# Attention and mixture-of-experts layer on eight cores: expert weights gathered as f32, no bf16 copy in memory, expert outputs added in two passes

## The chip, the cores and the metric

One Trainium2 chip, one program on all eight cores. Each core has its own tokens and needs nothing from the others. The time is device microseconds of the slowest core. "Before" is the kernel without the change.

## What is computed

The input x is (2, 8192, 1024) in f32. One pre-norm layer: causal attention with a combined query-key matrix and a combined value-output matrix, then a mixture of 16 experts (4 per token, taken from the 2 best of 4 groups) plus a shared expert.

```python
h = x + attn(layernorm(x))         # scores = xn @ qk @ xn.T / 32, causal, softmax
                                   # attn   = softmax(scores) @ xn @ ov
t = layernorm(h)
# gate: softmax over 16 logits; 2 of 4 groups by their maximum; 4 experts in them
h1 = einsum('td,edi->tei', t, w1)  # w1, w3: (16, 1024, 512)
h3 = einsum('td,edi->tei', t, w3)
y  = einsum('tei,eid,te->td', silu(h1) * h3, w2, c)   # w2: (16, 512, 1024)
z  = silu(t @ ws1) * (t @ ws3) @ ws2                  # shared, 1024 wide
out = h + y + z
```

## The kernel before, in words

Each core owns 16 blocks ("slots") of 128 tokens of one sequence, every fourth block, and reads the whole sequence as keys. Every engine has its own in-order program; semaphores tie them together. The order of TensorE's work is written out in `tensor_order`, and other engines follow the same step numbers.

**Attention** runs as 72 jobs (`JOBS`: a panel of 1024 keys times a slot), one job per step; `NSTEP` steps in all, with probability turns and value products one and two steps behind. `FIN[m]` is the step after which slot m is finished: from there on it is normalised, multiplied by `ov` (`fov`), the residual is added (`way_out`, L774), the result is stored to `out` (`out_d[m]`, L570), normalised again, split into a high and a low bf16 part (`HI`, `LO`), turned, and its 16 logits are formed (L1288). `HI` is stored as a row of `xr_d` (L573), from which the expert stage gathers. The input rows come through three staging buffers `STG`, loaded by SyncE's hardware queue (`sync`, `LOADS`); the residual rows use the same three buffers.

During attention GpSimd's queue also converts the weights: 32 transfers memory to memory, `wb13<-w13_img` (L539, `convert`), turn w1 and w3 of all experts from f32 to a bf16 copy `wb13`. All stores of `out` and `xr_d` before the experts, and the f32 to bf16 loads of `ov` and of the shared expert (`SHW13` at step 67, L566; `SHW2`) go through this same GpSimd queue (q0, software). SyncE has q1 (hardware).

**Shared expert, first half** (slots 0 to 7). Eight of its sixteen up pieces (`sup`, L1303, 16 matmuls of 512 columns each) are put in steps 74 to 81, beside the end of the last slots (`FILL0`); the other eight follow, beside the routing on VectorE. Then eight down pieces (`sdown`, L1317) go through the one PSUM tile `PB` and a two-deep buffer `ZB`, and each result is added to `out` in memory by an accumulating transfer on GpSimd's queue (`zadd`, L618).

**Routing** on VectorE: softmax, top groups and experts, the place of each token in its expert's list, the list of tokens per tile (`tokens(k)`, `TOKI`), the weight row per tile (`WIX`).

**Experts**: 79 tiles of 128 tokens, in four interleaved streams (`tile_of`), so that four expert sets are in SBUF. Per tile: rows gathered from `xr_d` (`rows`, three buffers `XIN`, L613), turned by TensorE, evacuated by VectorE to `XT`; 64 matmuls (`up`, L1360); silu and product; 8 matmuls (`down`, L1377); result stored to `ys_d`. `weights13(i)` (L595) and `weights2(i)` (L604) are issued for each tile, but where a tile has the same expert as the one before it in its stream, the indices lie out of bounds and nothing is moved. W13 is gathered as bf16 from `wb13` (16 KB a partition), W2 as f32 from `w2_img` and cast on the way.

**End**: `out` is read back slot by slot (`FA`, L520), four gathers from `ys_d` per slot (`GB`, L658, 64 in all, 512 KB each) are weighted and added on VectorE (L997), and `out` is stored (L523). TensorE meanwhile does the second half of the shared expert (`ZE`, added at L1003).

Of the kernel before, what the change touches and what calls it, by code (L numbers as in the profile page):

```python
# [32 lines left out]
W2_CAST = True  # L33


def tile_of(i):
    return STREAM[i % NSTR] + i // NSTR
# [4 lines left out]
for _name, _n in (("i16", 16), ("j16", 16), ("it", NTILE), ("same", NTILE), ("p", 1), ("lt4", 16), ("lt16", 256),  # L42
                  ("m128", 16)):
    TAB[_name] = (_at, _n)
    _at += _n
# [15 lines left out]
FIN = [14, 16, 23, 25, 33, 35, 45, 47, 55, 57, 64, 66, 69, 71, 73, 75]  # L61
# [16 lines left out]
LOADS = sorted(LN + [("res", m, FIN[m] + 3) for m in range(NSLOT)], key=lambda e: e[2])  # L78
LOADI = {(what, k): n for n, (what, k, s) in enumerate(LOADS)}
KEYS_BY_STEP = {}  # L80
for _what, _k, _s in LN:
    if _what == "key" and _s >= 0:
        KEYS_BY_STEP.setdefault(_s, []).append(_k)


# [4 lines left out]
FILL0 = 74  # L90
# [21 lines left out]

def tensor_order():
# [3 lines left out]
    for s in range(NSTEP):  # L117
# [74 lines left out]
def build_program():  # L192
# [13 lines left out]
    wb13 = nc.dram_tensor("wb13", [NW, 8192], BF16).ap()  # L206
    wb2 = None if W2_CAST else nc.dram_tensor("wb2", [NW, 4096], BF16).ap()
    xr_d = nc.dram_tensor("xr_d", [NT, D], BF16).ap()
    ys_d = nc.dram_tensor("ys_d", [NROW, D], F32).ap()
    w2_src = w2_img if W2_CAST else wb2  # L210

    with contextlib.ExitStack() as stk:
# [44 lines left out]
        POSI = at("POSI", o + 4288, TOPK * NSLOT, I32)  # L257
        GW4 = at("GW4", o + 4544, TOPK * NSLOT, F32)
# [38 lines left out]
        TOKF = at("TOKF", A_OV + 15232, 80, F32)  # L297
        LA = at("LA", A_ACC + 24 * KB, 2 * 2048, BF16)
# [3 lines left out]
        GB = at("GB", A_ACC, 8 * D, F32)  # L302
        FA = at("FA", A_KV, 4 * D, F32)
# [12 lines left out]
        def stg(what, k):  # L316
            n = LOADI[(what, k)] % 3
            return STG[:, n * D:(n + 1) * D]

# [23 lines left out]
        def lane(m):  # L343
            return 1 if m in (12, 13) else 0
# [36 lines left out]
        xr_out, cv_done = sem("xr_out"), sem("cv_done")  # L381
        x2_one = [sem("x2_one0"), sem("x2_one1")]
# [8 lines left out]
        l_ab, l_mm, l_ev = sem("l_ab"), sem("l_mm"), sem("l_ev")  # L391
        x_in = [sem(f"x_in{i}") for i in range(3)]
# [73 lines left out]

        def sil(n):
            return SIL[:, (n % 2) * 512:(n % 2) * 512 + 512]
# [4 lines left out]
        def xin(i):  # L473
            return XIN[:, (i % 3) * D:(i % 3 + 1) * D]

        def gb(n):
            return GB[:, (n % 8) * D:(n % 8 + 1) * D]
# [15 lines left out]
        def sync(s):  # L493
            w = Once(s)
            s.dma_start(GWF[:, :], gwt_img).then_inc(gw_in, 16)
            for n, (what, k, step) in enumerate(LOADS):
                if n >= 3:
                    was, wk, _ = LOADS[n - 3]
                    if was == "res":
                        w.wait_ge(f_add, wk + 1)  # L500
                    else:
                        w.wait_ge(ln_norm, LNI[(was, wk)] + 1)
                src = x_seq[k * 128:(k + 1) * 128, :] if what == "key" else x_own[k]
                s.dma_start(stg(what, k), src).then_inc(stg_in[n % 3], 16)
            w.wait_ge(f_mm, NSLOT)
            s.dma_start(TABS[:, :], tabs).then_inc(tab_in, 16)
            for i in range(NTILE):
                j = tile_of(i)
                w.wait_ge(y_ev0, i + 1)
                w.wait_ge(y_ev1, i + 1)  # L510
                s.dma_start(ys_d[j * 128:(j + 1) * 128, :], two(YS, i, D)).then_inc(y_out[i % 2], 16)
# [3 lines left out]
            w.wait_ge(h3_mm, NTILE)  # L515
            for m in range(NSLOT + 3):
                if m < NSLOT:
                    if m >= 4:
                        w.wait_ge(fb_out[m % 4], 16 * (m // 4))
                    s.dma_start(fa(m), out_d[m]).then_inc(fb_in[m % 4], 16)  # L520
                if m >= 3:
                    w.wait_ge(fa_add, n_adds(m - 3))
                    s.dma_start(out_d[m - 3], fa(m - 3)).then_inc(fb_out[(m - 3) % 4], 16)  # L523
            for h in range(4):
                w.wait_ge(fb_out[h], 16 * NSLOT // 4)

# [1032 lines left out]
```

## Time and profile before

| | us |
|---|---|
| median of three runs (1723.67 to 1747.19) | 1725.07 |
| the profiled execution, its own time | 1719.7 |
| its span, slowest core (core 6) | 1717.7 |
| the eight cores' spans | 1691.4 to 1717.7 |

Core 6 is the one read. Busy in its span: TensorE 1378.2 us (80%), VectorE 762.2 (44%), ScalarE 593.3 (35%), GpSimd 360.7 (21%). In views by stretch, "PEclk" is the granted TensorE clock (1.00 is 2.4 GHz, 0.50 is 1.2 GHz), "DMA share" the mean busy share of the 16 DMA engines, GB/s what they wrote. A cast transfer is counted with its bf16 bytes. In a line of waits the figures are the total in us, how often, and the longest. TensorE's per-tile rhythm in the expert stage without any wait is 5.75 us.

### The profile page before, as it was taken

The page shows a single profiled execution, that of the slowest core. Times are in us where ns is not written, and L with a number is a line of the kernel's source. Part 1 is how long each engine was busy: PE and PEld are TensorE (multiplying, and loading weights), DVE is VectorE, ACT ScalarE, POOL GpSimd, SP SyncE. Part 2 cuts the span into 40 slices and gives each one's busy share as a digit, 9 for nine tenths or more (in the row PEclk, how much of TensorE's full clock was granted, in tenths as well). Part 3 has the DMA queues.
Part 4 walks back from the last instruction along what each step waited for, and adds up shares of the span by engine and source line. Part 5 has one row for each costly group of instructions (what it writes and reads, how often), then busy time and mean ns, then how long its engine had stood idle before and what let it go on. Part 6 is the DMA issues. An engine that isn't in the chain of part 4 may idle for free.

```text
span 1717.7 us, 31600 instructions; the slowest of 8 cores (1691.4 to 1717.7 us)
## 1 busy us (share of the span) xinstructions
PE 1378.2 (80%) x11840; PEld 851.4 (50%) x11840; DVE 762.2 (44%) x1239; ACT 593.3 (35%) x985; POOL 360.7 (21%) x398
## 2 busy tenths in 40 slices
PE   3799999999999898857784168898898898888850
PEld 1344445455455444433332057777677777673320
DVE  4544346565556666533463112332232333225566
ACT  3655445555465767534311011111111111111110
POOL 1000000000000000000001223444433444325442
PEclk9999999999999999979896589999999999989975
DMA  7565768777666675533205759697676767758998
GB/s 164 147 110 111 125 99 163 124 136 125 130 131 152 135 178 130 115 108 90 52 1 147 141 172 258 185 285 229 184 207 186 185 199 208 197 142 269 327 314 300
DMA packets 80181, 286.05 MB, mean 167 GB/s; under 512 B 25056, under 2 KB 25568, under 8 KB 70432
## 3 DMA queue, kind: packets, MB, share of 16 engines
q0 software_dynamic: 49936, 175.19, 48.4%
q1 hardware_dynamic: 30096, 108.85, 18.4%
q8 instruction: 96, 1.57, 0.4%
q14 instruction: 53, 0.43, 0.1%
HBM read 533.22 MB, written 100.14 MB: 369 GB/s over the span
## 4 chain that ended last, share of the span: by engine, by line
PE 54%; DMA 27%; DVE 7%; issue 6%; ACT 3%; POOL 2%; DVEq 0%; SPq 0%; ACTq 0%; POOLq 0%
PE S L1246 12%; PE S L1360 12%; DMA XIN<-xr_d,TOKI 11%; PE PB L1262 10%; PE T L1216 5%; DMA out<-FA 5%; PE PB L1377 4%; PE S L1303 3%; DMA out<-ZB 3%; PE S L1228 3%; PE S L1274 2%; DMA out<-ACC 2%; DMA STG<-x_own 2%; DMA GB<-ys_d,POSI 2%; DMA STG<-x_seq 1%
## 5 line engine op out<-in xcount | busy, mean ns | idle before, releaser
L1360 PE MATMUL S<-XT,W 128*128 128x128 bf16 x5056 | 314.9, 226 | 0.6 <-DVE XT L957 0.6
L1360 PEld LDWEIGHTS S<-XT,W 128*128 128x128 bf16 x5056 | 305.8, 102 | 1.0 <-issue 0.7
L1246 PE MATMUL S<-K,Q 128*128 128x512 bf16 x1088 | 256.9, 390 | 12.4 <-DVE ACC L774 8.3
L1262 PE MATMUL PB<-V,PTS 128*128 128x512 bf16 x1088 | 246.6, 379 | 0.0
L1246 PEld LDWEIGHTS S<-K,Q 128*128 128x128 bf16 x1088 | 107.0, 100 | 144.0 <-issue 30.4
L977 DVE TENSOR_TENSOR AT<-SIL,S 128x512 bf16<-128x512 f32 x79 | 54.3, 688 | 253.6 <-PE S L1360 253.6
L1262 PEld LDWEIGHTS PB<-V,PTS 128*128 128x128 bf16 x1088 | 103.2, 98 | 111.5
L1377 PE MATMUL PB<-W,AT 128*128 128x512 bf16 x632 | 149.3, 379 | 0.1
L1303 PE MATMUL S<-XF,SHW 128*128 128x512 bf16 x512 | 125.5, 407 | 24.7 <-DVE APR L802 20.9
L595 POOL DMA_INDIRECT W<-wb,WIX x79 | 78.3, 991 | 301.5 <-PE S L1360 206.4
L1096 ACT COPY PTS<-T 128x1024 bf16<-128x1024 bf16 (+1 forms) x72 | 69.3, 963 | 200.4 <-PE T L1216 200.3
L1317 PE MATMUL PB<-SHW,APR 128*128 128x512 bf16 x256 | 65.9, 416 | 88.1 <-ACT ZB L1149 72.4
L1200 ACT COPY YS<-PB 128x512 f32<-128x512 f32 x79 | 46.3, 586 | 236.3 <-PE PB L1377 215.9
L1195 ACT ACTIVATE SIL<-S 128x512 f32<-128x512 f32 x79 | 47.2, 597 | 230.8 <-PE S L1360 230.8
L957 DVE COPY XT<-T 128x1024 bf16<-128x1024 bf16 x79 | 54.5, 691 | 156.2 <-PE T L1216 156.2
L733 DVE TENSOR_REDUCE SM<-S 128x1 f32<-128x1024 f32 (+1 forms) x56 | 64.8, 1157 | 130.3 <-PE S L1246 130.3
L1216 PE MATMUL T<-IDB,XIN 128*128 128x128 bf16 x632 | 51.3, 228 | 79.3 <-DMA XIN<-xr_d,TOKI 79.3
L997 DVE SCALAR_TENSOR_TENSOR FA<-GB,GW,FA 128x1024 f32<-128x1024 f32 x64 | 82.3, 1286 | 51.1 <-DMA FA<-out 25.1
L1303 PEld LDWEIGHTS S<-XF,SHW 128*128 128x128 bf16 x512 | 52.0, 103 | 94.9 <-issue 45.2
L539 POOL DMA_DIRECT2D wb<-w_img x32 | 16.8, 525 | 390.5 <-PE S L1246 390.5
L658 POOL DMA_INDIRECT GB<-ys_d,POSI x64 | 77.1, 1205 | 86.3 <-DVE FA L997 50.0
L1216 PEld LDWEIGHTS T<-IDB,XIN 128*128 128x128 bf16 x632 | 42.7, 102 | 102.5 <-issue 89.8
(150 smaller groups left out, 1709.8 us busy)
## 6 DMA issues: line engine op xcount, KB each, us to landing
ys_d<-YS SPq DMA_DIRECT2D x79, 512.0 KB, 5.8
STG<-x_seq SPq DMA_DIRECT2D x64, 512.0 KB, 6.8
wb<-w_img POOLq DMA_DIRECT2D x32, 1024.0 KB, 13.0
STG<-x_own SPq DMA_DIRECT2D x32, 512.0 KB, 6.9
out<-ACC POOLq DMA_DIRECT2D x16, 512.0 KB, 5.4
FA<-out SPq DMA_DIRECT2D x16, 512.0 KB, 7.7
out<-FA SPq DMA_DIRECT2D x16, 512.0 KB, 9.2
xr_d<-HI POOLq DMA_DIRECT2D x16, 256.0 KB, 2.6
```

The costliest lines, as they stand in the source:

```text
L595: g.indirect_dma_start(W13[wi(i)][:, :], None, wb13, bass.IndirectOffsetOnAxis(ap=WIX[:, j:j + 1], axis=0), bounds_check=last, oob_is_err= ...
L658: g.indirect_dma_start(gb(n), None, ys_d, bass.IndirectOffsetOnAxis(ap=POSI[:, k * NSLOT + m:k * NSLOT + m + 1], axis=0)).then_inc(gb_in[n ...
L733: v.reduce_max(smc(C_NRM + j % 2), src, axis=AX.X, negate=True).then_inc(mx_done, 1)
L997: v.scalar_tensor_tensor(fa(m), gb(n), GW4[:, k * NSLOT + m:k * NSLOT + m + 1], fa(m), ALU.mult, ALU.add).then_inc(fa_add, 1)
L1096: s.copy(PTS[:, (j % 2) * 1024:(j % 2) * 1024 + width(j)], tb(("pt", j))[:, 0:width(j)]).then_inc(pt_ev, 1)
L1216: i = t.transpose(tb(x)[:, c * 128:(c + 1) * 128], src[:, c * 128:(c + 1) * 128], IDB[:, :])
L1246: i = t.matmul(sbuf_s(x)[:, bank * 512:(bank + 1) * 512], Q[:, d * NT + m * 128:d * NT + (m + 1) * 128], K[:, d * 1024 + bank * 512:d * 10 ...
L1262: i = t.matmul(PB[:, h * 512:(h + 1) * 512], PTS[:, lo:lo + 128], V[:, kt * D + h * 512:kt * D + (h + 1) * 512], start=(kt == 0), stop=(kt ...
L1303: i = t.matmul(sbuf_s(x)[:, part * 512:(part + 1) * 512], SHW13[half][:, lo:lo + 128], XF[:, d * NT + g * 512:d * NT + (g + 1) * 512], sta ...
L1317: i = t.matmul(PB[:, h * 512:(h + 1) * 512], APR[g][:, b * 512 + r * 128:b * 512 + (r + 1) * 128], SHW2[b // 4][:, lo:lo + 512], start=(b ...
L1360: ins = t.matmul(sbuf_s(x)[:, part * 512 + c * 128:part * 512 + (c + 1) * 128], W13[wi(i)][:, lo:lo + 128], two(XT, i, D)[:, d * 128:(d + ...
L1377: ins = t.matmul(PB[:, h * 512:(h + 1) * 512], two(AT, i, 512)[:, c * 128:(c + 1) * 128], W2[wi(i)][:, lo:lo + 512], start=(c == 0), stop= ...
```

## The change

- No conversion: `convert`, `wb13` and the 32 transfers are gone. `weights13` gathers f32 rows of `w13_img` (32 KB a partition read, 16 KB written), cast by the DMA.
- The shared expert's eight `sup` pieces of steps 74 to 81 move behind the last step: all sixteen, with the rank and the first two lists between them (`ROUTE`), alternate with routing operations on VectorE. Silu results go to `SILE`.
- `FIN` of slots 13 to 15 one or two steps earlier; four buffers ("lanes") for the way out instead of two.
- Residual rows are loaded straight into `acc(m)`; the stores of `out` and `xr_d` move from GpSimd's queue to SyncE's.
- `zadd` is gone: the shared results are stored to `z_d` by SyncE and added later.
- Experts: four `XIN` buffers instead of three; `XT` is evacuated by ScalarE instead of VectorE; tables in issue order; one of three list products per k goes to GpSimd.
- Two passes: `ys_d` is stored in issue order. Pass A, in tiles 34 to 76: for each slot `out` is loaded (slots 0 to 7 also `z_d`), four gathers `GA` fetch only rows of the first 32 tiles (others out of bounds), VectorE adds them (72 additions), `out` is stored. Pass B, at the end, does the same with the other rows; `SHW2` is loaded a second time before it.

```diff
-FIN = [14, 16, 23, 25, 33, 35, 45, 47, 55, 57, 64, 66, 69, 71, 73, 75]
+FIN = [14, 16, 23, 25, 33, 35, 45, 47, 55, 57, 64, 66, 69, 70, 73, 74]
+LANE = [0] * 12 + [1, 2, 0, 3]
+ROUTE = {6: [("rank", 0)], 13: [("list", 0)], 15: [("list", 1)]}
+PASS_A = [(0, m, k) for m in range(NSLOT) for k in (range(-1, TOPK) if m < 4 * NG_EARLY else range(TOPK))]
+IT_A = [HALF + 2 + (a * (NTILE - HALF - 5)) // len(PASS_A) for a in range(len(PASS_A))]
...
-        if FILL0 <= s < FILL0 + 8:
-            o.append(("sup", s - FILL0))
-    for k in range(8, 8 * NG_EARLY):
-        o.append(("sup", k))
+    for k in range(8 * NG_EARLY):
+        o += ROUTE.get(k, []) + [("sup", k)]
...
+                elif what == "res":
+                    w.wait_ge(f_norm, n + 1)
+                    s.dma_start(acc(n), x_own[n]).then_inc(res_in[n % 2], 16)
+                elif what == "x2":
+                    w.wait_ge(f_add, n + 1)
+                    s.dma_start(out_d[n], acc(n)).then_inc(x2_one[n % 2], 16)
+                else:
+                    w.wait_ge(g_hi, n + 1)
+                    s.dma_start(xr_d[n * 128:(n + 1) * 128, :], HI[lane(n)][:, :]).then_inc(xr_out, 16)
...
-                for n in range(NCV):
-                    if CV_STEP[n] == s:
-                        w.wait_ge(qk_done, min(s, NJ))
-                        convert(g, n)
...
-                g.indirect_dma_start(W13[wi(i)][:, :], None, wb13,
-                                     bass.IndirectOffsetOnAxis(ap=WIX[:, j:j + 1], axis=0),
+                g.indirect_dma_start(W13[wi(i)][:, :], None, w13_img[0:NW, :],
+                                     bass.IndirectOffsetOnAxis(ap=WIX[:, i:i + 1], axis=0),
...
-            def zadd(tt):
-                w.wait_ge(z_ev, 2 * tt + 2)
-                g.dma_start(out_d[tt], two(ZB, tt, D), accum_op=ALU.add).then_inc(z_out[tt % 2], 16)
...
             for i in range(NTILE):
-                if i + 3 < NTILE:
-                    rows(i + 3)
+                if i + NXIN < NTILE:
+                    rows(i + NXIN)
                 if i + 4 < NTILE:
                     weights13(i + 4)
                 if 1 <= i and i + 3 < NTILE:
                     weights2(i + 3)
+                for a, (_, m, k) in enumerate(PASS_A):
+                    if IT_A[a] == i and k >= 0:
...
+                        if a >= 4:
+                            w.wait_ge(fa_add, a - 3)
...
+                        g.indirect_dma_start(ga(a), None, ys_d[0:HALF * 128, :],
...
+            def add_a(a):
...
+                    w.wait_ge(ga_in[a % 4], 16 * gathers_a(a))
...
+                    v.scalar_tensor_tensor(fa(m), ga(a), GW4[0][:, k * NSLOT + m:k * NSLOT + m + 1], fa(m),
+                                           ALU.mult, ALU.add).then_inc(fa_add, 1)
...
+                due = [a for a in range(len(PASS_A)) if IT_A[a] + 1 == i]
+                for a in due[:1]:
+                    add_a(a)
                 if i >= 1:
                     w.wait_ge(y_mm, 2 * (i - 1) + 1)
                     w.wait_ge(y_out[(i - 1) % 2], 16 * ((i - 1) // 2))
                     v.tensor_copy(two(YS, i - 1, D)[:, 0:512], PB[:, 0:512]).then_inc(y_ev0, 1)
-                if i + 2 < NTILE:
-                    xev(i + 2)
+                for a in due[1:]:
+                    add_a(a)
```

## Rows read from the trace of the kernel before

**Rows 1.** Stretches: us, PE, PEld, DVE, ACT, POOL busy (x instructions), PEclk, DMA share, GB/s.

```profile
0.00:705.00 705.00, 634.58 (x4091) 328.49 (x4092) 385.39 (x696) 408.68 (x686) 34.31 (x71) 0.98 0.68 134
705.00:745.00 40.00, 21.45 (x130) 10.66 (x126) 13.14 (x24) 12.10 (x23) 1.59 (x3) 0.81 0.78 158
...
783.00:849.40 66.40, 51.68 (x342) 25.06 (x341) 22.76 (x39) 24.27 (x32) 5.07 (x10) 0.85 0.30 77
849.40:1024.80 175.40, 84.39 (x597) 47.19 (x596) 60.06 (x132) 19.37 (x32) 25.41 (x26) 0.75 0.46 108
1024.80:1250.00 225.20, 196.58 (x2612) 164.08 (x2610) 66.84 (x97) 38.81 (x66) 96.02 (x98) 0.95 0.79 224
1250.00:1553.00 303.00, 266.95 (x3474) 221.08 (x3472) 90.39 (x131) 52.06 (x89) 118.51 (x121) 0.94 0.68 189
1553.00:1717.70 164.70, 90.20 (x379) 37.42 (x377) 101.59 (x88) 18.92 (x32) 77.10 (x64) 0.80 0.94 309
```

**Rows 2.** TensorE's waits over the whole span: total us, times, longest.

```profile
PE T L1216 <- DMA XIN<-xr_d,TOKI: 79.3, 22, 14.8
PE PB L1317 <- ACT ZB L1149: 72.4, 4, 38.3
PE S L1242 <- DVE ACC L774: 24.1, 2, 21.9
```

**Rows 3.** Chain of work in order of time, 695 to 1030: start, us, what.

```profile
710.14 33.54 DMA out<-ACC
...
909.47 16.67 DMA out<-ZB
...
958.38 26.45 DMA out<-ZB
```

**Rows 4.** The shared up pieces (L1303) in two stretches: us, PE, PEld, PEclk, DMA, GB/s.

```profile
783.00:849.40 66.40, 38.62 (x133) 14.62 (x134) 0.85 0.30 77
849.40:882.00 32.60, 28.70 (x125) 12.29 (x123) 0.95 0.01 2
```

**Rows 5.** ScalarE by line, 783 to 849.4: busy us, mean ns, idle before.

```profile
L1137 ACT ACT_TABLE_LOAD x3 | 3.8, 1283 | 0.1
...
L1024 ACT ACT_TABLE_LOAD x2 | 2.6, 1283 | 0.0
```

**Rows 6.** VectorE by line in the routing, 849.4 to 950.

```profile
L926 DVE TENSOR_TENSOR LA<-BT,RQF 128x2048 bf16<-128x2048 bf16 x4 | 9.2, 2288 | 28.3 <-PE T L1346 28.1 <-DVE RQF L915 0.2
L802 DVE TENSOR_TENSOR APR<-SIL,S 128x512 bf16<-128x512 f32 x9 | 6.2, 686 | 11.4 <-PE S L1303 10.9 <-DVE TOP L876 0.2 <-DVE LOG L873 0.2
```

**Rows 7.** Stretches that hold two SHW13 casts, one W13 gather, four W2 casts.

```profile
711.00:741.00 30.00, 15.80 (x97) 7.95 (x95) 7.87 (x14) 5.92 (x12) 0.00 (x0) 0.82 0.98 188
1269.00:1276.00 7.00, 7.00 (x89) 5.36 (x87) 2.84 (x5) 1.18 (x2) 4.21 (x5) 1.00 0.90 324
956.00:982.00 26.00, 0.00 (x0) 0.00 (x0) 0.00 (x0) 0.00 (x0) 3.93 (x4) 0.50 1.01 171
```

**Rows 8.** DMA queues from 1250 to 1553: packets, MB, share of 16 engines.

```profile
q0 software_dynamic: 15326, 33.10, 47.4%
```

**Rows 9.** The same from 1553 to 1717.7.

```profile
q0 software_dynamic: 9216, 33.56, 64.0%
q1 hardware_dynamic: 4761, 17.34, 29.5%
```

**Rows 10.** Costliest groups of the page: busy, mean ns | idle before.

```profile
L595 POOL DMA_INDIRECT W<-wb,WIX x79 | 78.3, 991 | 301.5 <-PE S L1360 206.4
...
L997 DVE SCALAR_TENSOR_TENSOR FA<-GB,GW,FA 128x1024 f32<-128x1024 f32 x64 | 82.3, 1286 | 51.1 <-DMA FA<-out 25.1
L658 POOL DMA_INDIRECT GB<-ys_d,POSI x64 | 77.1, 1205 | 86.3 <-DVE FA L997 50.0
```

**Rows 11.** DMA issues of the whole span: median us from issue to landing, last.

```profile
FA<-out SPq DMA_DIRECT2D x16, 512.0 KB, 7.7
...
GB<-ys_d,POSI POOLq DMA_INDIRECT x64, 12.2
```

More of the change, by code:

```diff
@@ L41 @@
 _at = 0
[L42 removed]
+for _name, _n in (("i16", 16), ("j16", 16), ("it", NTILE), ("p", 1), ("lt4", 16), ("lt16", 256),
                   ("m128", 16)):
@@ L75 @@
 LNI = {(what, k): n for n, (what, k, s) in enumerate(LN)}
[L78 to L83, printed above, removed]
+SYNC = sorted([(LN[n - 3][2] + 0.6 if n >= 3 else -2, "rows", n) for n in range(len(LN))]
+              + [(FIN[m] + 0.7, "res", m) for m in range(NSLOT)] + [(FIN[m] + 3.7, "x2", m) for m in range(NSLOT)]
+              + [(FIN[m] + 5.7, "xr", m) for m in range(NSLOT)], key=lambda e: e[0])
 PREV = {2: 0, 3: 1, 4: 2, 5: 3, 7: 4}
@@ L343, in lane, with last_in_lane @@
         def lane(m):
-            return 1 if m in (12, 13) else 0
+            return LANE[m]
+        def last_in_lane(m, after):
+            return max([n + 1 for n in range(NSLOT) if LANE[n] == LANE[m] and n != m and FIN[n] < after], default=0)
         def nresc(j):
@@ L495, in sync @@
             s.dma_start(GWF[:, :], gwt_img).then_inc(gw_in, 16)
[L496 to L511, printed above, removed]
+            for _, what, n in SYNC:
+                if what == "rows":
+                    kind, k, _ = LN[n]
+                    if n >= 3:
+                        w.wait_ge(ln_norm, n - 2)
+                    src = x_seq[k * 128:(k + 1) * 128, :] if kind == "key" else x_own[k]
+                    s.dma_start(stg(kind, k), src).then_inc(stg_in[n % 3], 16)
+                elif what == "res":
[7 more added lines that the diff above has]
+                    s.dma_start(xr_d[n * 128:(n + 1) * 128, :], HI[lane(n)][:, :]).then_inc(xr_out, 16)
+                if what == "res" and n == NSLOT - 1:
+                    w.wait_ge(f_mm, NSLOT)
+                    s.dma_start(TABS[:, :], tabs).then_inc(tab_in, 16)
+            for tt in range(4 * NG_EARLY):
+                w.wait_ge(z_ev, 2 * tt + 2)
+                s.dma_start(z_d[tt], two(ZB, tt, D)).then_inc(z_out[tt % 2], 16)
             for h in range(2):
@@ L543, in gpsimd, with gathers_a, adds_a, adds_b @@
+        def gathers_a(a):
+            return sum(1 for b in range(a % 4, a + 1, 4) if PASS_A[b][2] >= 0)
+        def adds_a(m):
+            return sum(1 for _, n, _ in PASS_A if n <= m)
+        def adds_b(m):
+            return TOPK * (m + 1) + max(0, m + 1 - 4 * NG_EARLY)
         def gpsimd(g):
@@ L947, in vector @@
+            ones_a(0)
+            mul(10)
+            ones_b(0)
+            mul(11)
+            ones_a(1)
+            mul(12)
+            ones_b(1)
+            mul(13)
+            ones_a(2)
+            mul(14)
+            ones_b(2)
+            mul(15)
+            ones_a(3)
+            ones_b(3)
             w.wait_ge(l_mm, 4)
@@ L1311, in shared_down @@
                 w.wait_ge(s_mul, 8 * g + 8)
-                w.wait_ge(sh2_in[0], 16)
-                w.wait_ge(sh2_in[1], 16)
+                for half in range(2):
+                    w.wait_ge(sh2_in[half], 16 if tt < 4 * NG_EARLY else 32)
                 for h in range(2):
@@ L1525 @@
     put("j16", np.arange(16) * 128)
-    put("it", np.arange(NTILE))
-    put("same", [0.0 if j in STREAM else FAR for j in range(NTILE)])
+    order = np.array([tile_of(i) for i in range(NTILE)], np.float32)
+    put("it", order)
     put("p", np.arange(128)[:, None])
```

444 lines of the change are left out of this document (245 added, 199 removed).

## The prediction

> **What bounds the kernel now.** I read the page first for its shares, then cut the span into stages with the view by stretch, because an average over stages with different limits says little. [rows 1] shows them. Attention, up to 705, is TensorE's: 635 us busy of 705 at clock 0.98, while the DMA engines are 68% busy with the conversion and the key rows; nothing there waits for the conversion. From 705 to 1025 nobody is busy: TensorE has 190 us of work in 320. The expert tiles, 1025 to 1553, are TensorE's again, but with little room: the DMA engines are at 0.79 in the first part and 0.68 in the second. The end, from 1553, belongs to the DMA engines at 0.94.
>
> The waits of TensorE say what the idle time is [rows 2]: 79 us for gathered rows, 72 for the shared results `ZB`, 22 at one place for the residual addition. The chain by time says why [rows 3]. The store `out<-ACC` was issued at 710.1, right behind the two `SHW13` loads in the same queue, and landed 33.5 us later; and two waits of 16.7 and 26.5 us are accumulating stores of `ZB` which stand in that queue behind weight gathers.
>
> **The change, part by part.** The sum is made against the profiled execution's own 1719.7 us; the median of the runs, 1725.07, lies 0.3% above that.
>
> *Attention, 0 to 705: 0.* The 32 conversions go, and with them some half of the DMA load, but TensorE has 70 us idle, most of it in start-up and dependencies on the other engines. What hides the edit is TensorE's own work. Bounds: +5 (SyncE now waits for `f_add` and `g_hi` ahead of row loads behind them, and a late row load is late for layer norm and then keys) to -15.
>
> *The stall at 710: -22.* `out` stores leave GpSimd's queue, so the one at 710 no longer waits for 4 MB + 4 MB of f32. TensorE's wait there was 21.9 [rows 2]. It still shares the engines with the casts, and has some 15 us before TensorE runs dry, so I take all of it; bounds -10 to -25. The Trainium skill (DMA: Bandwidth & Descriptors, section "Issuing engines are not separate DMA queues") speaks against this part: transfers of all issuing engines run on the same 16 engines, so another issuer saves only issue time. By it the term would be about 0; this trace has the store landing only after both casts in its own queue, which is order within a queue and not bandwidth, and that wait is what moves away.
>
> *The tail, 783 to 849.4: -42.* Eight `sup` pieces hold TensorE for 38.6 of these 66.4 us [rows 4], partly at half clock, and bring ScalarE five table loads of 1.28 us between silu and exp [rows 5]. Without them the chain of slot 15 is left: 66.4 - 38.6 = 28, less some handovers and tables = 24. Bounds -25 and -48.
>
> *Routing and shared expert, 849.4 to 1024.8 (the fourth tile's matmuls): 175 becomes 140, -35.* Now all sixteen pieces stand here: 28.7 us for 125 matmuls [rows 4] gives 3.7 a piece, 59 for 16; VectorE's work beside them (lists of 2.29 each, products of 0.69 [rows 6]) fits under that. Lists and downs end some 40 us after: eight downs of about 4.8 with their evacuation. The first tile starts at 100. What was lost here before, 72 us for `ZB` [rows 2], goes, since plain stores on q1 replace the accumulating ones. In its place comes a queue: two W13 gathers at 48, then rows, four W2 (26 us for four [rows 7]), and W13 for tiles 2 and 3, which may only start when the downs have freed the buffers, at 109. Two `SHW13` loads, the same shape and cast as a W13 gather will be, took 30 us together [rows 7], so 14 to 15 each: tile 2's weights land at 123, tile 3's at 137. With 3 us for slower `ZB` stores: 140. Bounds 125 and 165. One product per list goes to GpSimd, hidden behind the pieces.
>
> *W13 as f32.* The bf16 gather took 7.0 us at share 0.90 [rows 7]; as f32 it is 14.5, +7.5 of all 16 engines. How many there are follows from the bytes: q0 moved 33.1 MB in the second part [rows 8], 45 tiles of 0.26 MB of rows make 11.8, and a W13 with its W2 is 3.15 MB: 7 pairs. The first part has 8 by the same count. The Trainium skill (DMA: Bandwidth & Descriptors, "Anatomy of one DMA") fits a GpSimd transfer as 2.0 us plus its bytes at 436 GB/s: 11.6 us if f32 bytes count. The trace's 15 is slower and is used. By the Trainium skill's fit the next two terms together would be some 50 us smaller.
>
> *Tiles up to 34 (225.2 us): +18.* Engine time 0.79 x 225.2 = 178, plus 8 x 7.5 = 238, over 0.97 = 245 at best; the fourth row buffer gives 5.75 us more slack per weight change, which about pays for the longer gather ahead of the rows. Bounds 0 and +40.
>
> *Tiles 34 to 78 (303.0 us): +81.* Pass A comes here. Engine time now 0.68 x 303 = 206. W13: 7 x 7.5 = 52. The gathers: 64 full ones cost 64.0% of 164.7 = 105 us in the end stage [rows 9]; 32 tiles of 79, or of 64 full ones, are 41 to 50%, so 43 to 53, I take 46. Loads and stores: 32 cost 29.5% of 164.7 = 49, so 1.5 each; 40 with the `z_d` loads are 61. Together 365, over 0.95 = 384. The other engines stay below: GpSimd has 3 issues of 0.99 + 0.3 and 1.5 of 1.2 + 0.3 per tile [rows 10] = 6.1 us, TensorE 5.75, VectorE 72 x 1.29 = 93 more on 90. What is queued behind what: a pass A gather stands in q0 behind a W13 gather issued just before it. VectorE waits for it in order, ahead of the evacuation of `PB` and the next product, and TensorE, at 5.75 us a tile, leaves it some 6.5 us from the gather's issue to its landing. With a 15 us W13 ahead it is late by about 10. Seven such stalls and 13 us each with what follows give 45 x 5.75 + 91 + 16 for late `FA` loads (7.7 us to land [rows 11]) = 366, near the engines' 384. Bounds +35 and +180.
>
> *The end, 164.7: -38.* q0 falls from 105 to 60, q1 stays at 49, 109 over 0.94 = 116, plus half of the `SHW2` reload (two casts like the four that took 26 us) and start-up: 127. VectorE's 101.6 [rows 1] lies under it. Bounds -20 and -50.
>
> Sum: 0 - 22 - 42 - 35 + 18 + 81 - 38 = -38, so 1682 us.
>
> **The rivals.**
>
> *B, the second part hides more: 1636.* The f32 gathers cost less than the `SHW13` rows say and pass A's fall between them, so that tiles 34 to 78 cost +35 only. For it: the engines were only 0.68 busy there [rows 1]. Against: by the rows the work is 365 us of engine time. The Trainium skill's fit, cited above, would lead to about 1630.
>
> *C, the change doesn't do what it says with the moved stores: 1727.* On SyncE's queue they are as late as before, since the cast loads fill all 16 engines (share 0.98 [rows 7]): the 22 us at 710 stay, and the `ZB` stores, beside two W13 casts, hold the downs up, which takes 23 of the 35 back. Against: the wait was 33.5 us for 512 KB [rows 3], which moved 188 GB/s would do in 3. It is a result of no change. The Trainium skill's rule on issuing engines, cited above, speaks for this rival.
>
> *D, slower: 1785.* One mechanism, in tiles 34 to 76: the gathers of pass A are late in every tile, not at seven. In-order VectorE carries each lateness to TensorE, and GpSimd, with 6.1 us of issue per 5.75 us tile, never gets ahead again. A `GB` gather took 12.2 us to land in the full end stage [rows 11], 6 more than the 6.5 there are. At 11.7 us a tile, which such a gather on each gives, 45 tiles are 527 us, 143 above the forecast; less the lateness that such a slow pace relieves (a slower pace leaves the engines idle) some 103. It decides from 10.3 us a tile on (1760 us).
>
> *E, rows out of bounds cost as much as others: 1785.* Then the gathers are 128 of full price, +105. Against: most weight gathers are out of bounds today, and the 33.1 MB leave no room for them [rows 8].
>
> **How the numbers follow.** Forecast 0.42, B 0.20, C 0.17, D 0.16, E 0.05. Two per cent, about what a measurement of this kernel can tell from no change, is 1691 and 1760. The forecast's own spread is 1650 to 1710; of its 0.42, 0.30 lies below 1691. Faster: 0.30 + 0.20 + 0.02 of C = 0.52; same 0.12 + 0.15 + 0.01 = 0.28; slower 0.20. The range leaves out most of D and E and the low end of B: 1615 to 1765.
>
> **What the profile after would show.** Right if: no store waits near 710; the logits end by 790; the fourth tile starts by 930; each W13 gather lasts 14 to 15 us; the DMA share in tiles 34 to 78 is over 0.9 and VectorE waits there for `GA`; the end takes under 135 us. Wrong if tiles past 34 take under 7.5 us or over 10, or if ScalarE, with the evacuation of `XT`, or GpSimd's issuing ends the waits of TensorE.

## The result and the profile after

The kernel after takes 1831.88 us (median of four runs, 1816.17 to 1882.92), the kernel before 1729.36 beside it (four runs, 1723.67 to 1747.19). The ratio is 1.0544, 95% interval 1.0421 to 1.0667: slower by 5%, where 1682 was forecast. (In some executions of any of these kernels the cores of one die take longer; ratios leave such executions out, so they are not quite the quotients of the medians.)

First the page of after: its slowest core, its busy shares, slices, queues, and two of the costliest groups.

```profile
span 1825.9 us, 32212 instructions; the slowest of 8 cores (1761.0 to 1825.9 us)
...
PE   3799999999999989669658769668674867666781
...
PEclk9899999999999999879889879778896889878996
DMA  6322322112131335611986984996879697889887
...
q0 software_dynamic: 50096, 126.98, 34.9%
q1 hardware_dynamic: 41616, 146.57, 23.4%
...
L1471 PE MATMUL PB<-W,AT 128*128 128x512 bf16 x632 | 181.2, 433 | 117.8 <-DVE YS L1060 111.6
...
L1044 DVE SCALAR_TENSOR_TENSOR FA<-GA,GW,FA 128x1024 f32<-128x1024 f32 x64 | 82.1, 1283 | 166.7 <-DMA GA<-ys_d,POSI 145.5
```

The first 15 slices are attention, TensorE at 9. In the second half TensorE mostly falls to 6 to 8 and the DMA engines mostly stand at 7 to 9. The groups name a new wait: the down product (L1471) waits for VectorE's evacuation (`YS`, L1060), and VectorE waits for pass A's gather `GA` (L1044).

The page shows core 7, 45 us above the median core. Core 0, the shortest with 1761.0 us, is read below, by stretch (columns as in [rows 1]): attention, the last slots, the end of attention up to the logits, routing and shared expert, tiles 3 to 34, tiles 34 to 78, the end.

```profile
0.00:705.00 705.00, 635.02 (x4029) 330.06 (x4106) 388.21 (x702) 410.75 (x690) 6.54 (x19) 0.98 0.29 87
705.00:760.00 55.00, 47.64 (x326) 25.24 (x331) 29.61 (x50) 27.93 (x46) 2.11 (x4) 0.94 0.72 148
760.00:809.00 49.00, 23.82 (x227) 15.19 (x229) 22.02 (x38) 14.74 (x21) 0.74 (x2) 0.71 0.43 109
809.00:965.00 156.00, 119.96 (x779) 66.37 (x789) 58.75 (x138) 28.16 (x44) 35.99 (x26) 0.88 0.67 134
965.00:1185.00 220.00, 186.76 (x2451) 155.57 (x2481) 42.75 (x63) 65.22 (x93) 90.82 (x93) 0.94 0.86 197
1185.00:1620.00 435.00, 280.08 (x3468) 223.91 (x3510) 142.93 (x161) 92.38 (x131) 203.47 (x190) 0.84 0.87 218
1620.00:1761.00 141.00, 90.72 (x392) 39.00 (x397) 110.46 (x93) 20.11 (x34) 80.41 (x64) 0.85 0.85 275
```

Set against [rows 1]: tiles 34 to 78 took 303 us and now take 435, the rest is shorter or nearly equal. TensorE is busy 280 us of the 435, the DMA engines at 0.87: neither is full.

To compare stages across kernels I took, on each core, the start of the product `AT` of the 4th, 35th and 79th tile and of VectorE's first operation on the finished logits (`ROWM`), and of each the median over the eight cores. All times in us; the row "e8, e12" has the figures of e12.

| | logits | 4th tile | tiles 3–34 | tiles 34–78 | end | span |
|---|---|---|---|---|---|---|
| before | 847 | 1024.9 | 210.4 | 296.3 | 169.5 | 1701.8 |
| after | 809 | 967.0 | 222.8 | 444.1 | 146.2 | 1781.2 |
| e1: bf16 copy back | 812 | 950.9 | 193.3 | 398.6 | 146.6 | 1696.5 |
| e2: one pass | 809 | 965.5 | 229.7 | 362.3 | 179.4 | 1741.4 |
| e3: both back | 806 | 945.9 | 192.6 | 319.2 | 177.3 | 1646.2 |
| e4: no later weights | 809 | 964.7 | 178.1 | 345.3 | 147.7 | 1634.7 |
| e5: evacuate first | 809 | 966.7 | 226.7 | 412.7 | 149.1 | 1760.4 |
| e6: add a tile later | 809 | 968.2 | 225.5 | 418.3 | 149.0 | 1765.1 |
| e8, e12: e3, z at the end | 809 | 948.1 | 192.7 | 276.6 | 185.3 | 1604.8 |
| e9: e2, gathers in halves | 809 | 965.4 | 236.8 | 362.0 | 178.4 | 1743.2 |
| e10: no pass A additions | 811 | 968.2 | 228.3 | 417.1 | 151.1 | 1758.3 |
| e11: e12 with f32 weights | 810 | 969.6 | 228.7 | 327.0 | 183.8 | 1707.3 |
| e13: shared loads late | 796.5 | 974.0 | 225.5 | 445.1 | 144.5 | 1788.8 |

Attention is as it was (TensorE busy 635.0 us up to 705 on core 0, against 634.6 in [rows 1]), though the DMA share there fell from 0.68 to 0.29: the conversion had been hidden whole.

### The profile page after: what moved, and what is told of

Same layout as the page of the kernel before. It is cut to its first block, busy times and chain, and to the rows that moved or that the text cites. A ratio compares the mean times of both kernels' runs of the same rounds, so it can differ in the third digit from the quotient of the medians.

```text
span 1825.9 us, 32212 instructions; the slowest of 8 cores (1761.0 to 1825.9 us)
## 1 busy us (share of the span) xinstructions
PE 1430.0 (78%) x11840; PEld 868.8 (48%) x11840; DVE 795.4 (44%) x1240; ACT 660.5 (36%) x1058; POOL 419.7 (23%) x397
## 4 chain that ended last, share of the span: by engine, by line
PE 53%; DMA 22%; issue 10%; DVE 9%; ACT 3%; POOL 1%; another core or an unknown queue 1%; DVEq 0%; SPq 0%; ACTq 0%; POOLq 0%
PE S L1339 12%; PE PB L1355 9%; PE S L1454 9%; DMA XIN<-xr_d,TOKI 7%; DMA GA<-ys_d,POSI 6%; PE PB L1471 5%; PE S L1395 5%; PE T L1309 5%; PE S L1367 3%; DMA ys_d<-YS 3%; PE S L1321 3%; DVE FA L1076 2%; DMA GA<-z_d 2%; DMA z_d<-ZB 1%; PE PB L1409 1%
## 5 line engine op out<-in xcount | busy, mean ns | idle before, releaser
L1454 PE MATMUL S<-XT,W 128*128 128x128 bf16 x5056 | 326.9, 226 | 36.7 <-issue 27.8
L1454 PEld LDWEIGHTS S<-XT,W 128*128 128x128 bf16 x5056 | 307.8, 102 | 45.4 <-issue 44.9
L1471 PE MATMUL PB<-W,AT 128*128 128x512 bf16 x632 | 181.2, 433 | 117.8 <-DVE YS L1060 111.6
L1339 PE MATMUL S<-K,Q 128*128 128x512 bf16 x1088 | 255.0, 388 | 11.6 <-DVE ACC L822 7.4
L1053 DVE TENSOR_TENSOR AT<-SIL,S 128x512 bf16<-128x512 f32 x79 | 54.2, 686 | 362.3 <-PE S L1454 283.3
L1471 PEld LDWEIGHTS PB<-W,AT 128*128 128x128 bf16 x632 | 62.4, 106 | 200.6 <-issue 159.1
L1044 DVE SCALAR_TENSOR_TENSOR FA<-GA,GW,FA 128x1024 f32<-128x1024 f32 x64 | 82.1, 1283 | 166.7 <-DMA GA<-ys_d,POSI 145.5
L628 POOL DMA_INDIRECT W<-w_img,WIX x79 | 85.5, 1083 | 262.4 <-PE S L1454 185.0
L1395 PE MATMUL S<-XF,SHW 128*128 128x512 bf16 x512 | 114.8, 385 | 10.9 <-DVE APR L850 10.9
L636 POOL DMA_INDIRECT W<-w_img,WIX x79 | 83.9, 1061 | 141.5 <-PE PB L1471 74.3
L1309 PE MATMUL T<-IDB,XIN 128*128 128x128 bf16 x632 | 59.2, 245 | 63.3 <-DMA XIN<-xr_d,TOKI 59.7
L1277 ACT COPY XT<-T 128x1024 bf16<-128x1024 bf16 x79 | 80.1, 1015 | 58.5 <-PE T L1309 58.0
L1309 PEld LDWEIGHTS T<-IDB,XIN 128*128 128x128 bf16 x632 | 50.0, 112 | 91.1 <-issue 79.8
```

Of the source, the lines that this page charges most:

```text
L628: g.indirect_dma_start(W13[wi(i)][:, :], None, w13_img[0:NW, :], bass.IndirectOffsetOnAxis(ap=WIX[:, i:i + 1], axis=0), bounds_check=last, ...
L636: g.indirect_dma_start(W2[wi(i)][:, :], None, w2_img[0:NW, :], bass.IndirectOffsetOnAxis(ap=WIX[:, i:i + 1], axis=0), bounds_check=last, o ...
L1044: v.scalar_tensor_tensor(fa(m), ga(a), GW4[0][:, k * NSLOT + m:k * NSLOT + m + 1], fa(m), ALU.mult, ALU.add).then_inc(fa_add, 1)
L1277: s.copy(two(XT, i, D), tb(("xtp", i))[:, :]).then_inc(x_ev, 1)
L1309: i = t.transpose(tb(x)[:, c * 128:(c + 1) * 128], src[:, c * 128:(c + 1) * 128], IDB[:, :])
L1339: i = t.matmul(sbuf_s(x)[:, bank * 512:(bank + 1) * 512], own_q(Q, m, d), K[:, d * 1024 + bank * 512:d * 1024 + (bank + 1) * 512], start=( ...
```

## The experiments

### Which half costs: the f32 weights or the two passes?

Three kernels make a square with after: each part undone alone, and both undone.

**e1**, the bf16 copy and its 32 conversions put back:

```diff
+    wb13 = nc.dram_tensor("wb13", [NW, 8192], BF16).ap()
...
+                        convert(g, n)
...
-                g.indirect_dma_start(W13[wi(i)][:, :], None, w13_img[0:NW, :],
+                g.indirect_dma_start(W13[wi(i)][:, :], None, wb13,
```

> The kernel after, with the 32 conversions back on GpSimd's queue in attention and w1, w3 gathered from the bf16 copy; the two passes stay. Medians over the cores of the changed kernel are 967 us to the fourth tile, 223 for tiles 3 to 34, 444 for tiles 34 to 78, 146 for the end. Theory 'order': in tiles 34 to 78 VectorE, in order, waits for each pass A gather, whatever weights are in flight; the shorter W13 gather saves 7.5 us at each of some 7 places, 444 becomes about 390, and most of the loss stays; total about 1710. Rival 'engine work': the DMA engines' work sets the stage; 52 us less work, 444 becomes 375. Rival 'f32 is the whole loss': 444 becomes about 300 and the total about 1610.

Ratio 0.9974 (0.9928 to 1.002); the eleven runs took 1706.5 to 1890.5 us, median 1745.78. **e2**, all `ys_d` gathers at the end (only the shared results are still added in tiles 34 to 76):

```diff
-PASS_A = [(0, m, k) for m in range(NSLOT) for k in (range(-1, TOPK) if m < 4 * NG_EARLY else range(TOPK))]
+PASS_A = [(0, m, -1) for m in range(4 * NG_EARLY)]
...
-            step(v.tensor_scalar(LATE[:, :], POSG[:, :], 128.0 * HALF, None, ALU.is_lt))
+            step(v.tensor_scalar(LATE[:, :], POSG[:, :], 0.0, None, ALU.is_lt))
```

> The kernel after with all 64 expert gathers at the end again (eight additions of the shared results stay among the tiles); w1 and w3 stay f32. Theory 'order': the loss in tiles 34 to 78 goes nearly whole, 444 becomes about 315 (seven longer W13 gathers, 20 us over the 296 of before), the end goes from 146 to about 172; total about 1680, a little faster than before. Rival 'f32 is the whole loss': 444 stays above 420 and the total above 1770.

Ratio 1.0316 (1.0263 to 1.0369), 1774.35 us. **e3** is the edits of e1 and e2 together.

> Both undone: bf16 copy and one pass, so only the changes to the stores, the tail, the routing, the row buffers and XT's evacuation stay. Expected of both theories: fourth tile at about 955 (two W13 gathers 14 us shorter), 208 and 300 for the tiles, 172 for the end, total about 1640, 0.955 of before.

Ratio 0.9666 (0.9611 to 0.972), 1659.69 us. So both halves cost, and what is left of the change gains 3.3%. For e2, 315 us was expected of tiles 34 to 78 if the order of waiting were nearly the whole loss and over 420 if f32 were; the 362 measured lie between. By the median spans f32 costs 95 us with one pass (1741.4 − 1646.2) and 85 with two, the two passes cost 50 with bf16 and 40 with f32. Nearly additive: neither half causes the other's loss.

### Why are tiles 34 to 78 so slow?

My theory after e1 to e3 ("order"): in-order VectorE stands at `GA` and holds `PB`. On core 0 of after, waits from 1185 to 1620 (total us, times, longest):

```profile
DVE FA L1044 <- DMA GA<-ys_d,POSI: 194.5, 29, 21.1
...
PE PB L1471 <- DVE YS L1060: 154.2, 31, 17.2
...
DVE FA L1041 <- DMA GA<-z_d: 33.0, 7, 8.9
DVE FA L1044 <- DMA FA<-out: 22.5, 3, 9.4
```

One of them in the chain of work, same core (start, us, what):

```profile
1284.21 0.99 POOL GA L688
...
1285.51 26.36 DMA GA<-ys_d,POSI
...
1312.17 0.69 DVE YS L1060
...
1313.21 3.09 PE PB L1471 x7
```

The gather lands 26 us after its issue; the evacuation that TensorE needs comes behind it, and only then do the seven waiting matmuls run. The rival theory is that the DMA engines simply have too much to move. e4 to e6 were made to part them.

**e4** leaves out the computation's later weight loads, so that the casts are gone and pass A stays:

```diff
-            step(v.tensor_tensor(wsame[:, NSTR:NTILE], EI[:, NSTR:NTILE], EI[:, 0:NTILE - NSTR], ALU.is_equal))
+            step(v.tensor_tensor(wsame[:, NSTR:NTILE], EI[:, NSTR:NTILE], EI[:, 0:NTILE - NSTR], ALU.is_ge))
```

> The kernel after with the index test changed so that after the first four tiles no weights are loaded at all (it leaves out the later weight loads, so the experts' results are those of the first ones); pass A whole. Theory 'order': the pass A gathers are late in tiles without a weight load too, so tiles 34 to 78 still take over 7 us each, 310 to 340 in all, and VectorE still waits for GA. Rival 'engine work': 378 us of engine work less 7.4 pairs of 19 us are 237, under TensorE's 253; the tiles run at 5.75 us, about 260 in all, with no wait.

One run: 1679.41 us; tiles 34 to 78 took 345 us on the median core, 374 on the longest and 308 on the best, core 5. Core 5 by stretch and by waits, 1138 to 1446:

```profile
1138.00:1446.00 308.00, 267.25 (x3530) 217.10 (x3527) 140.25 (x157) 93.33 (x133) 215.88 (x194) 0.96 0.77 224
```

```profile
DVE FA L1044 <- DMA GA<-ys_d,POSI: 69.0, 25, 5.0
```

Even with no weight gather ahead and the engines at 0.77, VectorE waits 25 times for `GA`, each under 5 us, and a tile takes 7.0 us (core 5) or 7.8 (median core) instead of 5.75. The engines' work there is 0.77 × 308 = 237 us, under TensorE's 267, so by engine work alone the tiles would run at TensorE's pace. Pass A is late in many tiles, not only behind a weight gather.

**e5** moves pass A's additions behind the evacuation, **e6** consumes each gather one tile later:

```diff
-                for a in due[:1]:
-                    add_a(a)
...
-                for a in due[1:]:
+                for a in due:
```

> The kernel after, one order changed: on VectorE all additions of pass A due in a tile come behind the evacuation of PB, where one of them came ahead of it. Same work and same transfers. Theory 'order': a late gather now holds only the next product, not the evacuation that TensorE needs first; tiles 34 to 78 fall from 444 to about 405, the total by some 35 us, 0.98 of after. Rival 'engine work': no change, 444 +- 8.

```diff
-                due = [a for a in range(len(PASS_A)) if IT_A[a] + 1 == i]
+                due = [a for a in range(len(PASS_A)) if IT_A[a] + 2 == i]
```

> The kernel after, with each addition of pass A taken two tiles after its gather's issue in place of one. Same work. Theory 'order': the gather has a tile more to land, VectorE's wait for GA (194 us on core 0) falls to under 100, tiles 34 to 78 fall from 444 to 390 to 400. Against it within that theory: with four buffers the next gathers wait for these additions, and the rows and weights queue behind them on GpSimd, which can give the gain back. Rival 'engine work': no change.

e5: 1.0499 (1.0374 to 1.0623). e6: 1.051 (1.0397 to 1.0623), 1821.63 us. The profiled execution of e6 took 1884.53 us, most of the excess on cores 4 to 7, so the two are read on cores 0 to 3: there the median of tiles 34 to 78 is 439.5 us in after, 410 in e5 and 401.5 in e6 (on cores 4 to 7: 447, 431.5, 433.5). For e5 405 was expected, for e6 390 to 400 with the wait for `GA` under 100. But VectorE on core 0 waits for `GA` about as long as in after (194.5): 181.9 us in e6, and in e5, 1185 to 1610,

```profile
DVE FA L1044 <- DMA GA<-ys_d,POSI: 210.4, 34, 23.5
```

So order is a part, and something else holds the stage near 400 to 410. **e10** tests for it: all of pass A's transfers, paced by their landings, but none of its 72 additions (left out of the output).

```diff
-                            w.wait_ge(fa_add, a - 3)
+                            w.wait_ge(ga_in[a % 4], 16 * gathers_a(a - 4))
...
-                for a in due[:1]:
-                    add_a(a)
```

> The kernel after with every transfer of pass A (out and z loads, 64 gathers, out stores) but without VectorE's 72 additions there: the buffers are paced by the transfers themselves. It leaves out these additions, so the result lacks the rows of the first 32 tiles. Theory 'order': of the 444 us of tiles 34 to 78, what is over the DMA engines' own work (378 us on core 0 by its share 0.87 of 435) comes from VectorE standing at a late gather; without the additions the stage falls to that floor, 380 to 395. Rival 'issue and queue': GpSimd's issues and the one FIFO hold rows back, whoever adds; it stays over 430.

1.0537 (1.0476 to 1.0598), 1826.29 us; tiles 34 to 78 took 417 us on the median core, between the 380 to 395 of the one theory and the 430 of its rival. Core 0 by stretch, and two of its waits:

```profile
1187.00:1597.00 410.00, 287.35 (x3503) 235.10 (x3501) 61.22 (x89) 93.03 (x132) 183.38 (x188) 0.83 0.97 232
```

```profile
POOL GA L695 <- DMA GA<-ys_d,POSI: 133.4, 15, 22.2
...
PE T L1316 <- DMA XIN<-xr_d,TOKI: 103.5, 16, 22.7
```

Without a single addition the stage takes some 410 us on core 0 at DMA share 0.97: there the engines are the bound, and TensorE waits for its rows instead. On cores 0 to 3 (408 us as a median, share 0.97 to 0.98) after's 439.5 is thus some 408 that the transfers set and some 31 of VectorE's order on top, which e5 and e6 take back. On cores 4 to 7 e10 takes 438.5 at a share of only 0.88 to 0.92, 8.5 less than after; there the engines are not shown to be the bound, and e10 has a wait of its own, GpSimd's at the landing of earlier gathers. The whole times of e5, e6 and e10 differ from after's by less than their intervals; these readings are of the stage, not of the whole time.

### The shared results' eight loads

In e3 VectorE still waited for `GA<-z_d` (core 3, 946 to 1458):

```profile
DVE FA L1056 <- DMA GA<-z_d: 66.1, 8, 15.5
```

**e8** is e3 with pass A empty; `z_d` is read and added in the end stage, and the second `SHW2` load goes. **e12** is the same kernel again, with six runs, for an interval.

```diff
-PASS_A = [(0, m, -1) for m in range(4 * NG_EARLY)]
+PASS_A = []
...
+                        s.dma_start(zl(m), z_d[m]).then_inc(za_in[m % 4], 16)
...
+                    v.tensor_tensor(fa(m), fa(m), zl(m), ALU.add).then_inc(fa_add, 1)
...
-            for h in range(2):
-                r = slice((NEXP + h) * 128, (NEXP + h + 1) * 128)
-                g.dma_start(SHW2[h][:, :], w2_img[r, :]).then_inc(sh2_in[h], 16)
```

> The run e3 (bf16 copy, one pass, cores' median 1646, 0.967 of before) with the shared results of slots 0 to 7 added at the end from memory, in place of among the tiles, and SHW2 not loaded twice. Theory 'order': tiles 34 to 78 fall from 319 to 296 as before, since nothing late stands in VectorE's order there; the end grows by 8 loads of 1.5 us and loses the reload: 177 becomes about 180. Total about 1626, 0.955 of before. Rival 'work is work': 24 transfers less among the tiles, 8 more at the end, 16 x 1.5 = 24 us of engine time less; if tiles only keep step with that, 300 as well; told apart by VectorE's waits alone.

> The kernel of e8 once more, for an interval: bf16 copy, one pass, shared results added at the end. 0.94 of before, within 0.01; tiles 34 to 78 at 279 as a median of the cores.

e8: 1652.11 us median, 1621.86 lowest. e12: **1632.39 us, ratio 0.9416 (0.936 to 0.9472)**: it beats both kernels. Core 0 by stretch, tiles 3 to 34, 34 to 78, the end:

```profile
952.00:1138.00 186.00, 180.96 (x2475) 150.97 (x2473) 42.77 (x62) 65.19 (x93) 90.21 (x92) 0.98 0.83 229
1138.00:1410.00 272.00, 257.22 (x3523) 213.86 (x3521) 60.63 (x88) 91.82 (x131) 121.47 (x124) 0.99 0.80 216
1410.00:1600.00 190.00, 98.62 (x402) 40.22 (x399) 119.78 (x101) 20.09 (x34) 76.12 (x64) 0.78 0.90 293
```

TensorE is busy 257 of 272 us at granted clock 0.99. The eight awaited loads, the `out` loads and stores beside them, and the second `SHW2` load (in e3 it too falls in this stage, at 1431 to the 79th tile's 1444 on core 0) had cost 43 us together in the middle (319.2 − 276.6); the loads cost 8 in the end. No run parts the reload from the rest. The stage came out shorter than both theories had it (296 and 300).

### What does f32 cost, and is it bytes or packets?

**e11** is e12 with the f32 gather and without the conversion, so that f32 is alone.

```diff
-                g.indirect_dma_start(W13[wi(i)][:, :], None, wb13,
+                g.indirect_dma_start(W13[wi(i)][:, :], None, w13_img[0:NW, :],
```

> One pass, shared results added at the end (the run e8, cores' median 1604), but w1 and w3 as f32 with no conversion. If f32 costs the same with and without late loads in VectorE's order (95 us beside the bf16 copy in one pass, 85 in two), the total is about 1700 and tiles 34 to 78 take 322. Rival: the f32 cost comes through those loads, standing behind the longer gathers; then tiles 34 to 78 stay under 295 and the total is about 1650.

1.0047 (1.001 to 1.0084), 1740.47 us. Against e12 the median core loses 22 us up to the 4th tile, 36 in tiles 3 to 34, 50 from there to 78: f32 gives back all that the rest of the change wins. Core 0, 310 of the 321 us of its tiles 34 to 78:

```profile
1190.00:1500.00 310.00, 258.24 (x3369) 212.11 (x3366) 58.29 (x85) 90.39 (x129) 118.66 (x121) 0.92 0.82 186
```

The engines are only 0.82 busy and yet the longer gathers are paid nearly one to one (7 × 7.5 = 52 us of engine time by the prediction's count, 50 measured). A way in which that can happen stands in the waits of e2, core 3, 965 to 1560 (stores of `ys_d` late behind casts, so the evacuation waits for its buffer), and of e3, same core, 946 to 1458:

```profile
ACT YS L1292 <- DMA ys_d<-YS: 118.2, 19, 12.0
...
DVE YS L1060 <- DMA ys_d<-YS: 86.3, 18, 10.8
```

```profile
ACT YS L1307 <- DMA ys_d<-YS: 29.0, 11, 4.2
...
DVE YS L1075 <- DMA ys_d<-YS: 13.8, 10, 3.1
```

**e9** is e2 with each W13 gather in two of 4096 columns, so that packets are half as long and bytes the same.

```diff
-                g.indirect_dma_start(W13[wi(i)][:, :], None, w13_img[0:NW, :],
+                for part, img in ((0, w1_img), (1, w3_img)):
+                    g.indirect_dma_start(W13[wi(i)][:, part * 4096:(part + 1) * 4096], None, img,
```

> One pass and f32 weights (the run e2, cores' median 1741), with each W13 gather in two of half the columns, from two images: packets of 8 KB written, 16 KB read, in place of 16 KB and 32 KB, the same bytes, one GpSimd issue more per tile. Theory 'packets': the f32 gather costs 80 to 95 us more than the bf16 one because the ys stores on the other queue alternate with its long packets and are late (ScalarE and VectorE waited 69 and 50 us for them in tiles 34 to 70 of e2); with half the packet they are on time, tiles 3 to 78 fall from 592 to about 545. Rival 'bytes': the engine time of 4 MB in place of 2 sets it; no change, or 5 to 10 us worse for the issues.

1.0404 (1.0313 to 1.0495), 1800.16 us, tiles 34 to 78 as in e2 on the median core (362.0 against 362.3); for tiles 3 to 78 the packet theory had 545 where 592 became 599. VectorE and ScalarE still wait for the stores of `ys_d` (core 3, 965 to 1560):

```profile
ACT YS L1295 <- DMA ys_d<-YS: 111.4, 24, 10.3
...
DVE YS L1063 <- DMA ys_d<-YS: 65.2, 22, 8.4
```

So packet length is not what f32 costs in the main, and the bytes are what is left. A small part stays open: the waits are 28 us shorter than in e2, cores 0 to 3 take 348.5 us where e2 takes 359, cores 4 to 7 take 376.5 against 363.5, and e9 has one issue more per tile.

### Do the casts hold up the last stores of attention?

**e13** issues the `SHW13` and `SHW2` loads after the last logits.

```diff
-                if s == 67:
-                    w.wait_ge(pv_done, FIRST[6])
+                if s == NSTEP - 1:
+                    w.wait_ge(g_mm, NSLOT)
```

> The kernel after with the four cast loads of the shared expert (SHW13 at step 67, SHW2 at step 72) moved behind the last logits; only the time to the logits is asked (809 us after, 848 before), what follows waits for these loads and is later by some 40 us. Theory 'shared engines': the way out of slots 12 to 15 is longer than forecast because each store of out, on its new queue, still lands 9 to 10 us late beside the casts, and the second normalisation waits for it; without the casts the stores land in 5, and the logits come at 797. Rival 'the chain itself': the forecast left handovers and half-clock matmuls out; the logits stay at 806 to 810.

The chain of after, core 0, from 690 to 965, and under it that of e13, core 0, from 700 to 800:

```profile
728.34 9.80 DMA out<-ACC
...
764.95 9.09 DMA out<-ACC
...
791.34 4.98 DMA out<-ACC
...
872.06 12.75 DMA z_d<-ZB
886.09 17.27 DMA z_d<-ZB
904.64 14.28 DMA z_d<-ZB
...
935.39 23.48 DMA XIN<-xr_d,TOKI
```

```profile
727.56 5.09 DMA out<-ACC
...
756.96 6.38 DMA out<-ACC
...
780.83 3.49 DMA out<-ACC
```

The stores shorten and the logits come 12 us earlier (796.5 against 809, where 797 was expected); then the pieces wait for the late weights, the 4th tile starts 7 us later (not the 40 expected), and the one run took 1815.67 us. No gain, but it shows what stretched the stores.

## Why the prediction was wrong

**The step that failed** is tiles 34 to 78: forecast 303 + 81 = 384, measured 444. The rivals put in-order waiting for `GA` in every tile (D); the forecast put it at seven places, found 366 by it and 384 by the engines, and took the larger as the time.

The sizes were nearly right. Of engine time I had 365 us; core 0 of after has 0.87 × 435 = 378, though in e10 nearly the same bytes kept the engines busy for 0.97 × 410 = 398. Its queues over 1185 to 1620 (packets, MB, share), with the same view of the end from 1620 below:

```profile
q0 software_dynamic: 25176, 50.35, 59.1%
q1 hardware_dynamic: 11996, 43.70, 27.7%
...
GA<-ys_d,POSI POOLq DMA_INDIRECT x64, 6.4
```

```profile
q0 software_dynamic: 9322, 19.76, 48.3%
q1 hardware_dynamic: 5221, 18.96, 36.7%
```

59.1% of 435 is 257 us of q0 where the prediction's terms make 242 (47.4% of 303 [rows 8], + 52 + 46); q1 has 120 where they make 123. What failed is how they were put together. I let new transfers fill the idle third of the engines (0.68 in [rows 1]) up to 0.95, and took the stalls as a separate bound underneath. The runs show each part paid at about its engine time on top of the stage: 50 us for f32 (e11 − e12) where the terms have 52, and 117 for pass A with the shared loads and the `SHW2` reload (after − e11) where they have 46 + 61, the reload's 13 left out; 277 (e12) + 50 + 117 = 444. `GA` was waited for 29 times on core 0, not seven; a tile took 10.1 us. Rival D's mechanism is the one that came, near its threshold of 10.3 rather than at its 11.7; and below it lay, on cores 0 to 3, a bound of some 408 that the transfers set (e10), 24 above my 384. Both at once is what no single rival had, and D's 1785 is 47 short. With the waits the granted clock was 0.84 against 0.99 in e12, and TensorE was busy 280 us for what takes 257 there.

**The other terms**, as changes of the median core:

| step | forecast | measured | what the runs showed |
|---|---|---|---|
| attention | 0 | 0 | confirmed |
| stall at 710, tail | −64 | −38 | the stall went; stores of 9.8 and 9.1 us beside the casts hold the last slots |
| routing, shared expert | −35 | −20 | `z_d` stores of 12.8, 17.3 and 14.3 us hold the downs up |
| tiles to 34 | +18 | +12 | f32 +36 (e11 − e12), against −18 from 210.4 to 192.7 (e12) |
| tiles 34 to 78 | +81 | +148 | above |
| end | −38 | −23 | share 0.85 instead of 0.94; q1 52 us, not 49 |
| sum | −38 | +79 | |

The first rows add up to −58 instead of −99. Of the 117 us between −38 and +79, 67 are the failed step, 41 these first rows, 15 the end, and tiles 3 to 34 are 6 the other way. The stall itself went as forecast: the last score product starts on the median core at 737 instead of 760, −23 against −22. The Trainium skill (DMA: Bandwidth & Descriptors, "Issuing engines are not separate DMA queues") says that another issuer gets no engines of its own. This trace agrees on the shared engines, as the store's 9.8 us are 5.1 when the casts are elsewhere (e13). It does not agree with the section's word that only issue time is saved: the 33.5 us behind the casts [rows 3] fell to 9.8, as order within the queue is gone. Rival C was right in the effect of its second half, but not shown right in its cause: the `ZB` stores land in 12.8 to 17.3 us where I had allowed 3 in all, and 15 of the 35 are gone. But they are as late when no W13 is cast. The chain of e12, core 0, from 855 to 960:

```profile
889.00 18.41 DMA z_d<-ZB
...
908.68 12.50 DMA z_d<-ZB
...
922.46 11.81 DMA z_d<-ZB
...
936.32 9.05 DMA XIN<-xr_d,TOKI
```

With bf16 weights the stretch from logits to 4th tile is 139 to 140 us (e3, e12). That it meets the forecast is chance, since the forecast had priced two f32 gathers, 14 us longer together; the stretch is late by some 14 us with bf16 weights and by 18 with f32. What the f32 gathers add shows in the rows behind them, 23.5 us to land against 9.1.

The W13 gather as f32 was sized at 14.5 us. From its first packet to the end of its last the median over the cores is 15.1 in after (lowest tenth 12.8) against 8.0 before, so +7.1 where +7.5 was forecast. The Trainium skill's fit (same page, "Anatomy of one DMA") gave an estimate of 11.6 us; the measurement decides, and it is higher. (By that estimate 15 gathers are 15 × 2.9 = 44 us less, not the 50 that the prediction has.)

In the end, against [rows 9], q0 fell from 105 to 68 us of engine time (48.3% of 141) where 60 was forecast, and q1 took 52 (36.7%) where 49 was. That is 120 instead of 109, at share 0.85 instead of 0.94. VectorE is busy 110.5 of the 141; why the share fell is not shown.

**The slowest core.** 79 of the median core plus 1719.7 is 1799, the profiled execution took 1827.51 and the median run 1831.88. The rest is core 7: 45 us over the median core, where before the slowest was 16 over (1717.7 against 1701.8). Its tiles 3 to 34 took 220 us before, 215 in e3, 255 in after and 259 in e11, and in after TensorE waited 50.8 us there for gathered rows, against 18.6 on core 6, which has as many weight changes (8). Those of core 7 lie closer together, four in the 65 us from 987; that this is why it pays more for each is argued, not shown. The time is that of the slowest core; the prediction read one core and priced the mean.

Of the marks that I set: no store near 710 waits long, each gather lasts about as long as said (15.1 us, 14 to 15 said), and VectorE does wait for `GA`; logits by 790 (809), the 4th tile by 930 (967), a share over 0.9 (0.87) and an end under 135 (146) failed, and a tile over 10 us (10.1) had been named as a sign of being wrong.

**Rivals B and E** fell: f32 cost what the `SHW13` rows say and nothing of it was hidden. With a full price for the rows out of bounds q0 would have needed some 50 us more in tiles 34 to 78; it took 257 where half of the price makes 242.

## To carry to other kernels

An idle third of the DMA engines was not room here: in an in-order pipeline whose per-tile transfers are waited for, each added transfer is late for somebody, so add its engine time to the stage unless every wait behind it has slack. Put work that is waited for where nothing else waits (the end, at +8 us for the 43, part of which was the reload), and take an in-order engine's wait for a transfer behind the evacuation that the bound engine needs (some 30 us of the stage in e5). The conversion under 635 us of matmuls cost nothing; the same weights read as f32 in the stages without slack cost 103 us (e11 against e12).

## What the runs showed of the hardware that I had not expected

- Halving a cast gather's packets at the same bytes left the stage as it was on the median core (e9, 362.0 against 362.3 us), with the stores beside it still waited for.
- 512 KB stores of `out` from SyncE's queue took 9.8 and 9.1 us beside f32 cast loads, and 5.1 and 6.4 without (e13). Those of `z_d` beside the weight gathers took 12.8 to 17.3 us with W13 cast (after) and 11.8 to 18.4 without (e12).
- Leaving out 72 VectorE additions, 93 us of work, did not change the whole time beyond its interval (e10 against after): on cores 0 to 3 the transfers alone hold the stage at 408 us.
- On cores 4 to 7 of after TensorE shows short gaps inside groups of 64 matmuls with nothing waited for (on core 7 27.8 us over 58 places at L1454, 20.8 to 33.0 on cores 4 to 6), on cores 2 and 3 10.8 and 7.4 us, on cores 0 and 1 none. Before has none of them on cores 4 to 7, and e12 has 3.7 to 5.8 us. Why is open; no run was made for it.
